# A two-layer graph attention network: the end of attention turned on TensorE, and more buffers in the last stage

## What was changed

For the last chunk of a layer the inverse sums are spread over 32 columns per head by VectorE, turned by two TensorE transposes, and copied from PSUM to `divisor`. The flags are turned by TensorE too, and the decision is taken from PSUM; their DRAM tensor is gone. The parts of the last weights, and of the first half of entry 0's attention, are made at the end of the second attention (and again at the end of the guarded one), in place of the queries and keys. The last stage has four buffers for rows where it had two, and three for attention where it had two; it is written out for all eight entries where it was a loop, and the last entry is stored tile by tile. A load of rows waits for the store of an earlier entry. The projection stages share the semaphores of their row loads.

```diff
                         load_for_projections()
                     else:
                         load_for_last_products()
-            if layer == 1:
-                sp.wait_ge(flagged, GROUPS + 2)
-                sp.dma_start(scratch.flags.rearrange("a p -> p a"), any_zero[:]).then_inc(flags_stored, 16)
             store(LAST_CHUNK - 2)
-            store_inverse(LAST_CHUNK - 1)
-            if layer == 1:
-                sp.wait_ge(flags_stored, 16)
-                sp.dma_start(flags[:], scratch.flags).then_inc(flags_loaded, 16)
-            load_divisor(LAST_CHUNK - 1)
             store(LAST_CHUNK - 1)
...
+            if layer == 1:
+                act.wait_ge(scored, LAST)
+                act.wait_ge(shared.last_w_loaded, 32)
+                act.wait_ge(shared.last_att_loaded[0], 16)
+                last_parts_high(nc, act, shared, parts_high)
...
                 dve.wait_ge(exp_done, (d + 1) * CT)
                 nc.vector.reciprocal(inverse[:, d % 2, 0:HG * QT], row_sums[:, d % 2].rearrange("p j u -> p (j u)")).then_inc(inverted, 1)
                 dve.wait_ge(inverted, d + 1)
+                if d == LAST_CHUNK - 1:
+
+                    nc.vector.tensor_copy(inverse_wide[:], inverse[:, d % 2, 0:HG * QT].rearrange("p (j u) -> p u j", j=HG).unsqueeze(3).broadcast_to([P, QT, HG, HD])).then_inc(spread, 1)
+                    return
                 nc.vector.transpose(inverse_t[:, d % 2], inverse[:, d % 2]).then_inc(inverse_turned, 1)
 
             def divide(d):
                 dve.wait_ge(pv_done, d + 1)
-                dve.wait_ge(divisor_loaded, 16 * HG * (d + 1))
                 if d >= 2:
                     dve.wait_ge(out_stored[d % 2], 16 * (d // 2))
+                if d == LAST_CHUNK - 1:
+                    dve.wait_ge(spread_turned, 1)
+                    nc.vector.tensor_copy(divisor[:, d % 2], t_ps[:, 0, 0:CHUNK]).then_inc(spread, 1)
+                    dve.wait_ge(spread, 2)
+                else:
+                    dve.wait_ge(divisor_loaded, 16 * HG * (d + 1))
                 nc.vector.tensor_tensor(out_t[:, d % 2], o_ps[:, 0:CHUNK], divisor[:, d % 2], ALU.mult).then_inc(out_ready, 1)
...
                     invert(cc - 1)
                 if x % CT == DIVIDE_AT and 2 <= cc < LAST_CHUNK:
                     divide(cc - 2)
+                if x == LAST + TRAIL - 1:
+                    divide(LAST_CHUNK - 2)
...
                 flag(GROUPS - 1)
                 dve.wait_ge(flagged, GROUPS + 1)
                 nc.vector.reduce_max(any_zero[:], maybe_zero[:], axis=mybir.AxisListType.X).then_inc(flagged, 1)
-            divide(LAST_CHUNK - 2)
+                last_parts_low(nc, dve, shared, parts_high, parts_low)
             divide(LAST_CHUNK - 1)
             if layer == 1:
-                dve.wait_ge(flags_loaded, 16)
-                nc.vector.reduce_max(shared.decision[:], flags[:], axis=mybir.AxisListType.X).then_inc(shared.decided, 1)
+                dve.wait_ge(flags_turned, 1)
+                nc.vector.reduce_max(shared.decision[:], t_ps[0:1, 1, 0:P], axis=mybir.AxisListType.X).then_inc(shared.decided, 1)
...
             for kt in range(NT):
                 values(LAST_CHUNK - 1, kt)
+            pe.wait_ge(spread, 1)
+            for u in range(QT):
+                last = nc.tensor.transpose(t_ps[:, 0, u * P:(u + 1) * P], inverse_wide[:, u].rearrange("p j f -> p (j f)"), ident[:])
+            last.then_inc(spread_turned, 1)
+            if layer == 1:
+                pe.wait_ge(flagged, GROUPS + 2)
+                nc.tensor.transpose(t_ps[0:1, 1, 0:P], any_zero[:], ident[:]).then_inc(flags_turned, 1)
...
+def last_parts_high(nc, act, shared, ready):
+
+    w_parts, att_parts = shared.last_parts()
+    att = shared.last_attended(0).rearrange("p (g c) n -> p g c n", g=KD)
+    nc.scalar.activation(w_parts[:, 0], shared.last_weights(), ACT.Copy).then_inc(ready, 1)
+    for c in range(2):
+        nc.scalar.activation(att_parts[:, 0, :, c], att[:, :, c], ACT.Copy).then_inc(ready, 1)
+
+
+def last_parts_low(nc, dve, shared, ready, done):
+    w_parts, att_parts = shared.last_parts()
+    att = shared.last_attended(0).rearrange("p (g c) n -> p g c n", g=KD)
+    dve.wait_ge(ready, 1)
+    nc.vector.tensor_tensor(w_parts[:, 1], shared.last_weights(), w_parts[:, 0].bitcast(F32), ALU.subtract).then_inc(done, 1)
+    for c in range(2):
+        dve.wait_ge(ready, c + 2)
+        nc.vector.tensor_tensor(att_parts[:, 1, :, c], att[:, :, c], att_parts[:, 0, :, c].bitcast(F32), ALU.subtract).then_inc(done, 1)
```

The last stage:

```diff
+    ROWS, ATTS, BANKS = 4, 3, 4
     with ExitStack() as ctx:
         m = Mem(nc, ctx, "finish")
-        w_parts = m.sb("w_parts", [P, 2, KD, D], F32R)
-        xs = [shared.last_rows(i) for i in range(2)]
-        atts = [shared.last_attended(i).rearrange("p (g c) n -> p g c n", g=KD) for i in range(2)]
-        w, bo = shared.last_weights(), shared.last_bias()
+        w_parts, att_first = shared.last_parts()
+        xs = [shared.last_rows(i) for i in range(2)] + [m.sb(f"x{i}", [P, NT, D])[:] for i in range(2, ROWS)]
+        atts = [shared.last_attended(i) for i in range(2)] + [m.sb("att", [P, KD * CHUNKS, CHUNK])[:]]
+        bo = shared.last_bias()
         att_parts = m.sb("att_parts", [P, 2, 2, KD, CHUNKS, CHUNK], F32R)
-        y_ps = m.ps("y_ps", [P, 4, HALF])
-        att_loaded, x_loaded = shared.last_att_loaded, shared.last_x_loaded
+        y_ps = m.ps("y_ps", [P, BANKS, HALF])
+        att_loaded = shared.last_att_loaded + [m.sem("att_loaded")]
+        x_loaded = shared.last_x_loaded + [m.sem(f"x_loaded{i}") for i in range(2, ROWS)]
         att_high_ready = m.sem("att_high_ready")
         att_low_ready = m.sem("att_low_ready")
...
+        def att_of(b):
+            return atts[b % ATTS].rearrange("p (g c) n -> p g c n", g=KD)
+
+        def stores_of(b):
+
+            return 2 if b < B - 1 else NT
+
         @block.sync
         def _(sp):
-            def load_att(b, i):
-                sp.dma_start(shared.last_attended(i),
-                             scratch.o[bass.ds(b * (KD * CHUNKS) + LATE, KD * CHUNKS)].rearrange("s p n -> p s n")).then_inc(att_loaded[i], 16)
-
-            def load_x(b, i):
-                sp.dma_start(xs[i], scratch.x1[bass.ds(b, 1)].rearrange("a (t p) d -> p (a t) d", p=P)).then_inc(x_loaded[i], 16)
-
-            def store(b, i):
-                for t in (NT // 2, NT):
-
-                    rows = slice((t - NT // 2) * P, t * P)
-                    m.hold(sp, added, b * NT + t + 4)
-                    sp.dma_start(out[bass.ds(b, 1), rows].rearrange("a (t p) d -> p (a t) d", p=P), xs[i][:, t - NT // 2:t]).then_inc(stored[i], 16)
-
-            load_att(1, 1)
-            load_x(1, 1)
+            def load_att(b):
+                sp.dma_start(atts[b % ATTS], scratch.o[b * (KD * CHUNKS) + LATE:(b + 1) * (KD * CHUNKS) + LATE].rearrange("s p n -> p s n")).then_inc(att_loaded[b % ATTS], 16)
+
+            def load_x(b):
+                sp.dma_start(xs[b % ROWS], scratch.x1[b].rearrange("(t p) d -> p t d", p=P)).then_inc(x_loaded[b % ROWS], 16)
+
+            def store(b):
+                tiles = NT // stores_of(b)
+                for i in range(stores_of(b)):
+                    sp.wait_ge(added, b * NT + (i + 1) * tiles)
+                    sp.dma_start(out[b, i * tiles * P:(i + 1) * tiles * P].rearrange("(t p) d -> p t d", p=P),
+                                 xs[b % ROWS][:, i * tiles:(i + 1) * tiles]).then_inc(stored[b % 2], 16)
+
+            for i in range(2):
+                sp.wait_ge(out_stored[i], 16 * (KD * KD * CHUNKS // 2))
+            for b in range(1, ROWS):
+                if b < ATTS:
+                    load_att(b)
+                load_x(b)
             for i in range(2):
                 sp.wait_ge(out_stored[i], 16 * (GROUPS * CHUNKS // 2))
-            with sp.Fori(0, B // 2 - 1) as pair:
-                for i in range(2):
-                    b = 2 * pair + i
-
-                    m.hold(sp, att_low_ready, (b + 1) * CHUNKS)
-                    load_att(b + 2, i)
-                    store(b, i)
-                    m.hold(sp, stored[i], 32 * (pair + 1))
-                    load_x(b + 2, i)
+            for b in range(B):
+                if b + ATTS < B:
+                    sp.wait_ge(att_low_ready, (b + 1) * CHUNKS - 2)
+                    load_att(b + ATTS)
+                if b and b + ROWS - 1 < B:
+                    sp.wait_ge(stored[(b - 1) % 2], 32 * ((b - 1) // 2 + 1))
+                    load_x(b + ROWS - 1)
+                store(b)
             for i in range(2):
-                store(B - 2 + i, i)
-            for i in range(2):
-                sp.wait_ge(stored[i], 32 * (B // 2))
+                sp.wait_ge(stored[i], 16 * sum(stores_of(b) for b in range(i, B, 2)))
...
-            pool.nop().then_inc(multiplied, 2 * NT)
-            pool.nop().then_inc(added, 4)
-            pool.wait_ge(shared.last_w_loaded, 32)
-            with pool.Fori(0, B, 2) as b0:
```

(108 more changed lines are left out.)

## The computation

```python
h = relu(layernorm(x))
x = x + attention0(h, adj)              # scores / sqrt(32) + beta * adj, masked where adj <= 0
h = relu(layernorm(x))
# layer 1
a = einsum('bnhd,bmhd->bhnm', q, k) * SCALE + encoding_bias[:, None, :, :]
pad_mask = all(a == 0, axis=-1)         # rows that are zero throughout
a = nan_to_num(softmax(where(pad_mask[..., None], -inf, a)))
o = einsum('bhnm,bmhd->bnhd', a, v).reshape(B, N, HIDDEN)
x = x + (o @ Wo.T + bo)
```

## Baseline

| | us |
|---|---|
| median of 3 runs (3753.15 to 3755.98) | 3754.16 |
| the profiled execution's own time | 3757.65 |
| its span in the profile | 3755.8 |
| TensorE (PE) busy | 3640.1 |
| VectorE (DVE) busy | 3157.6 |
| ScalarE (ACT) busy | 2929.7 |
| GpSimd (POOL) busy | 734.7 |

### One profiled run, no edit

One profiled execution on the slowest core, in us unless ns is written; L12 is line 12 of the kernel. 1 busy time (PEld: TensorE's weight loads), 2 busy tenths in 40 slices (PEclk: granted clock), 3 DMA queues, 4 the chain that ended last, 5 costly groups with the idle time before them and its releaser, 6 DMA issues. The chain is left out here.

```text
span 3755.8 us, 87023 instructions
## 1 busy us (share of the span) xinstructions
PE 3640.1 (97%) x31680; PEld 2887.9 (77%) x31680; DVE 3157.6 (84%) x5863; ACT 2929.7 (78%) x5373; POOL 734.7 (20%) x298
## 2 busy tenths in 40 slices
PE   8998999999999999999889999999999999999978
PEld 6887777777777777777777877777777777777768
DVE  6665999999999999998655579999999999999965
ACT  3233999999999999998222269999999999999951
POOL 1223445352617171600000000000000000000026
PEclk9999999999999999999899999999999999999989
DMA  6666435353434444442777744444343435343428
GB/s 241 238 232 225 142 97 149 89 151 102 144 104 132 131 120 136 115 125 70 251 263 264 262 156 133 122 125 140 114 133 105 140 101 152 92 149 93 140 93 288
DMA packets 336753, 569.16 MB, mean 152 GB/s; under 512 B 59025, under 2 KB 242290, under 8 KB 336338
## 3 DMA queue, kind: packets, MB, share of 16 engines
q1 hardware_dynamic: 325330, 518.01, 44.1%
q0 software_dynamic: 11008, 45.62, 3.7%
HBM read 386.47 MB, written 176.95 MB: 150 GB/s over the span
## 5 line engine op out<-in xcount | busy, mean ns | idle before, releaser
L888 DVE CUSTOM_DVE_ANT_0 rows_attend<-s_ps_attend,bias_shared 128x1024 f32<-128x1024 f32 x1536 | 1842.0, 1218 | 53.4 <-PE s_ps_attend L961 4.0
L852 ACT ACTIVATE rows_attend<-rows_attend,neg_max_attend 128x1024 f32<-128x1024 f32 x1536 | 1785.0, 1162 | 4.4 <-DVE neg_max_attend L888 4.4
L974 PEld LDWEIGHTS t_ps_attend<-ident_shared,rows_attend 128*128 128x128 f32 x12288 | 1403.8, 141 | 324.7 <-ACT rows_attend L852 162.6
L974 PE MATMUL t_ps_attend<-ident_shared,rows_attend 128*128 128x128 f32 x12288 | 1617.2, 274 | 4.5 <-ACT rows_attend L852 2.0
L733 ACT COPY probs_attend<-t_ps_attend 128x512 f32<-128x512 f32 x1920 | 1119.8, 584 | 126.4 <-PE t_ps_attend L974 125.4
L961 PE MATMUL s_ps_attend<-k_st_shared,q_st_shared 128*128 128x512 f32 x3072 | 1089.3, 436 | 8.0 <-DVE neg_max_attend L888 4.7
L733 DVE COPY probs_attend<-t_ps_attend 128x512 f32<-128x512 f32 x1152 | 792.0, 688 | 138.1 <-PE t_ps_attend L974 137.2
L988 PE MATMUL o_ps_attend<-probs_attend,v_attend 128*32 128x256 f32 x12288 | 742.2, 382 | 2.1 <-DVE out_t_attend L902 2.1
L988 PEld LDWEIGHTS o_ps_attend<-probs_attend,v_attend 128*32 128x32 f32 x12288 | 360.9, 109 | 337.0 <-issue 139.6
L961 PEld LDWEIGHTS s_ps_attend<-k_st_shared,q_st_shared 128*128 128x128 f32 x3072 | 465.0, 191 | 10.7 <-issue 9.2
L608 PE MATMUL unit_ps_project<-h_t_project,w_parts_project 128*128 128x512 f32 x1728 | 421.4, 399 | 5.8 <-DVE bias_shared L513 5.8
(11 more groups left out here) (50 smaller groups left out, 1321.1 us busy)
## 6 DMA issues: line engine op xcount, KB each, us to landing
q_st_shared<-q_parts SPq DMA_DIRECT2D x768, 128.0 KB, 3.1
k_st_shared<-k_parts SPq DMA_DIRECT2D x768, 128.0 KB, 2.7
bias_shared<-in_adj SPq DMA_DIRECT2D x128, 512.0 KB, 7.1
q_parts<-bias_shared SPq DMA_DIRECT2D x24, 1024.0 KB, 4.6
k_parts<-bias_shared SPq DMA_DIRECT2D x24, 1024.0 KB, 4.0
v_attend<-v_rows SPq DMA_DIRECT2D x48, 512.0 KB, 4.0
divisor_attend<-inverse_sums SPq DMA_DIRECT2D x768, 32.0 KB, 1.9
attended_t<-out_t_attend SPq DMA_DIRECT2D x192, 128.0 KB, 1.7
```

The source lines that it names most:

```text
L852: nc.scalar.activation(rows[:, n % 4], rows[:, n % 4], ACT.Exp, bias=neg_max[:, n // TILES % 2, t:t + 1], scale=-1.0, accum_out=row_sums[: ...
L888: nc.vector.tensor_tensor_reduce(out=rows[:, n % 4], in0=s_ps[:, n % 2], in1=shared.bias_of(layer, b)[:, q], scale=-1.0, scalar=BIG, op0=A ...
L974: last = nc.tensor.transpose(t_ps[:, (2 * n + half) % T_BANKS, k * P:(k + 1) * P], rows[:, n % 4, half * HALF + k * P:half * HALF + (k + 1 ...
```

## Expected

DMA was taken to bound the last stage, just above TensorE. 8.4 us at the seam, 17 in the stage and 1 in the first layer, some 26 off 3754.2, less a little for unrolled code, gave 3730 us, between 3720 and 3742.

## Timing with the edit

Faster: a run takes 0.77% less time than it did.

The changed kernel takes 3726.14 us (median of 4 runs, 3721.92 to 3727.21) against 3754.22 us for the kernel before (4 runs, 3753.15 to 3755.98): ratio 0.9923, 95% interval 0.9905 to 0.994. That is 28.1 us less. The two profiled spans are 3725.1 and 3755.8 us, 30.7 us apart.

The account below looks back on a forecast made before the run.

Parts of the forecast that it names:

- The stage's term: Last stage: more buffers keep the DMA queue full, 102 to 108 us instead of 125.9, saving 17 us.
- the seam's: Between attention and last stage: stage starts at 3621.5 instead of 3629.9 us, saving 8.4 us.
- The detour through DRAM: Seam: inverse sums and flags turned on TensorE, not sent through DRAM; decision near 3615.3 instead of 3623.64 us.
- 5 us of low parts on VectorE: Seam: VectorE makes low parts from 3609.6 us on, about 5 us, before the decision near 3615.3.
- The pause before the last stage: Between decision and the last stage's first instruction: the same 6.0 us as before.
- The parts made early: Seam: parts made before the decision, so the first product, formerly 5.5 us behind, comes with the stage's start.
- just above TensorE: Last stage: DMA bounds it at 102 to 108 us, TensorE's 576 products needing 98.5 us.
- the rate of a full queue: Last stage: about 320 to 340 GB/s when full, from 319 at DMA share 0.94 and 337 at 1.05.
- TensorE's own time: Last stage: 576 products need 98.5 us, from 117 products in 20 us.
- The third buffer of attention: Last stage: three attention entries with four of rows free loads from waiting for stores; no separate size given.
- The first layer: First layer's end: turning on TensorE leaves about 1 us of the 2.0 us detour, saving 1 us.
- The fear for the unrolled code: Last stage: straight-line code starves behind full DMA, stage 140 us, kernel 3764 us; chance of slower 0.02.

## Afterwards

### Why the forecast held, and which term of it was off

The forecast was 3730 us with a range of 3720 to 3742; 3726.14 was measured. Its sum was 8.4 us for an earlier start of the last stage, 17 us for a shorter stage and 1 us in the first layer, and it put some 2 us back on for unrolled code. In the traces the stage starts at 3620.3 instead of 3629.9 us, 9.6 earlier, and takes 104.8 instead of 125.9, 21.1 less; that is all of the 30.7 us between the two spans. Counted from the last value product the stage starts 10.1 us earlier. The stage's term was too small by some 4 us, because the forecast named the wrong bound for it, and the seam's by 1.7. The medians are only 28.1 us apart, and the forecast is 3.9 us above the measured median.

**The main cause of the measured outcome.** Two things carry the 28.1 us in about equal parts. One is the seam between attention and the last stage, where the decision no longer waits for DRAM and the operands' high and low parts are made early: the first product of the last stage comes 15.1 us earlier in the traces. The other is the buffers of the last stage, above all those for rows: the 576 products of the last stage take 101.9 us instead of 115.8, since no load of rows waits any more for the store of the entry just finished. With two buffers for rows and two for attention, and all else as changed, the kernel took 3738.9 us, and TensorE waited 8.6 us in four waits, as in the kernel before (8.9 us). From the last value product of attention to the end the kernel before took 143.2 us and the changed one 112.1. Undone one at a time, the buffers cost 14.9 us of that, the way of the inverse sums and flags 10.4 and the early parts 4.6, 29.9 of the 31.1 together. Another 1.7 us went behind the last product, where the last store is one tile instead of half an entry; no run undoes that alone.

**The detour through DRAM.** The forecast took the wait of VectorE for the broadcast inverse sums and the flags as wholly exposed and put the decision near 3615.3 us instead of 3623.64. It came at 3614.34, 1.3 us after the last value product instead of 11.1. With the detour alone put back it came 11.2 us after that product, and the kernel took 3734.5 us. The forecast allowed 2.7 us; its 5 us of low parts on VectorE were 3.1 and ended before the copy of the transposes started. The forecast did not tell the two trips apart. In the kernel before the store of the flags, 0.5 KB, took 9.4 us to land; SyncE waited 7.2 us for it and 1.8 us more for the store of the inverse sums before it issued the loads of the divisor. At the end of the first attention, where no flags are stored, it waited 0.9 us there. This makes the flags' store the likely cause of most of the 11.1 us, but no run put one trip back without the other.

**The pause before the last stage.** From the decision's end to the stage's first instruction 6.0 us were forecast, as before; 5.7 were measured, and much the same in every kernel run.

**The parts made early.** Before, they held the first product back by 5.5 us. With them alone put back into the last stage the kernel took 3729.6 us, and the stretch from the last value product to the end grew by 4.6 us. The forecast counted the 5.5 us in the first product's time, but not in the sum: its stage was bound by DMA, so only the 8.4 us of an earlier start counted. Read strictly, it would have made these parts worth nothing.

**What bounds the last stage: the step that failed.** The forecast took 34.6 MB at 320 to 340 GB/s, hence 102 to 108 us, as the bound, "just above TensorE", and put the stage at 109 us with the last store. It took 104.8 us, with TensorE busy for 101.8 of them and not one wait. That 104.8 lies inside 102 to 108 is luck: 34.6 MB in 104.8 us is a mean of 330 GB/s, but TensorE set that pace, and the two bounds lay close together. With a third of the products left out the stage took 99.7 us at a mean of 347 GB/s, and even then GpSimd's adds were 51.0 us of the chain that ended last. DMA's bound is therefore at least 5 us below the 104.8 us that TensorE sets, not above it; how far below is open.

The term that was mis-sized is the rate of a full queue. The forecast took the 319 GB/s at a share of 0.94 and the 337 at 1.05 as nearly full. The same trace had windows of 10 us at 375 and 370 GB/s, at shares of 1.08 and 1.07, so that a share of 0.94 was not full there. With the change five windows in a row show 363 to 371 GB/s at 1.05 to 1.08, and the three after them 330, 342 and 394. TensorE's own time was forecast as 98.5 us from 117 products in a window of 20 us, where products that cross the window's edges count whole. Nine products every 1.56 us make 99.8 us, and the first 36 took 8.23 us where that pace gives 6.2: together the 101.8 measured.

The Trainium skill, "HBM Reference", section "Specifications (TRN2)", says that a core has an effective share of about 358 GB/s, and that a core streaming alone measures well above it, about 425 GB/s. The changed kernel runs on one core, and five windows in a row lie above the share, at 363 to 371 GB/s, with one at 394; no window of 10 us here reached 425.

**The waits cost more than their length.** The forecast had no term for the clock. With the buffers alone undone TensorE's waits were 8.6 us, but the stretch from the last value product to the end grew by 14.9: the same 576 products were busy for 108.1 us at a mean granted clock of 0.94, against 101.8 at 0.98. Not every wait did this. In the kernel before the 72 products after a wait of 2.50 us took 12.77 us, close to the 12.5 of full clock, and the 72 after a wait of 2.58 us took 14.34. Why the two differ is not shown.

```profile
3696.76 12.77 PE L1496 MATMUL y_ps_finish<-w_parts_finish,att_parts_finish 128*128 128x384 f32 x72 [2.50 <-DVE bias_shared L1472]
3712.11 14.34 PE L1496 MATMUL y_ps_finish<-w_parts_finish,att_parts_finish 128*128 128x384 f32 x72 [2.58 <-DVE bias_shared L1472]
```

Windows of 2 us from 3712 on show a granted clock of 0.59, 0.55 and then 1.00. The Trainium skill, "TensorE: Matmul & The Clock Gate", section "Part 1: The HAM clock gate", states that the clock has only two levels, 1.2 and 2.4 GHz; the trace agrees, as 0.59 and 0.55 lie near the lower one and the window behind them is at the upper.

The forecast needed no term for this, because it sized the stage as it would be without waits and not what the waits took.

**The third buffer of attention.** In the forecast it was named beside the row buffers and given no share. With four buffers for rows and two for attention the kernel took 3725.7 us, no other time than the change; one wait of 2.3 us came back.

**The first layer.** 1 us was forecast, and the divide came 1.05 us earlier in the traces. That was lost among other differences on the way: the second attention began 0.5 us later in the changed kernel's trace than in that of before. In seven traces that start lies anywhere between 2184.7 and 2187.9 us, so no cause is shown for it.

**The fear for the unrolled code.** It was to starve behind a full queue, and some 2 us were put on for it. It did not: 576 products ran without a wait, five windows in a row at a DMA share of 1.05 to 1.08.

### What to carry to other kernels

When loads, stores and an engine's work share a buffer, write the ring down (store, load, bias, add: 15.5 us per entry here) and hold it against the engine's own work for one entry (12.5 us): more buffers break the ring where it is longer, and the buffer that lies on it pays most (of the time behind attention, four for rows instead of two took 12.2 us, the third for attention 2.7). Size DMA's bound from the fullest windows of a trace (here 370 and 375 GB/s) and not from longer ones in which the queue runs dry, and when two bounds lie within 5%, say what each part of a change is worth under either. A value that goes to DRAM and back only to be turned can cost little (2.0 us past the last product in the first layer) or much (11.1 us in front of the decision), so look at which transfer the queue waits for: here a store of 0.5 KB that took 9.4 us to land stood ahead of the rest.

### What the runs showed of the hardware that was not expected

- From the decision's start to the first instruction of the stage behind it it took 6.3 us before, and 5.9 to 6.1 us with the change and in all five variants.
- The store of the flags, one value from each of 128 partitions to a row of 0.5 KB, took 9.4 us to land (8.5 with the detour put back), with a DMA share of 0.00 from 3611 to 3620; the store of a whole chunk of attention, 128 KB, takes 1.7 us in the median.
- Some short waits of TensorE (2 to 3.4 us) were followed by products at a lower clock, 6.3 us of extra busy time for 8.6 us of waits in the kernel with two buffers each, and one of 2.50 us was not; a pause of 17.3 us cost hardly more than those of 6.8 us (8.59 against 8.23 and 8.53 us for the first 36 products).
- Loads and stores in flight together reached 363 to 371 GB/s over five windows of 10 us, and did not slow TensorE: 59 to 60 products per window at a DMA share of 1.05 to 1.08, as at 0.70 before.
